# Column sums for two layer norms: fp32 matmuls replaced by bf16 matmuls on bf16 copies

## The edit

The fp32 ring stays for the transposes. Each half is also copied by VectorE into a new bf16 tile (`ab5`, `fb8`), the tile of squares (`sq5`, `sq8`) becomes bf16, and `stats_mms` takes a bf16 column of ones when its data are bf16. The statistics wait for the copy instead of the eviction. The sums are still accumulated in fp32 PSUM.

```diff
@@ -162,6 +162,8 @@
     ones_row_d = nc.inline_tensor(np.ones((1, 128), np.float32), "ones_row")
     neg_row_d = nc.inline_tensor(np.full((1, 128), -1.0, np.float32), "neg_row")
     ones_col_d = nc.inline_tensor(np.ones((128, 1), np.float32), "ones_col")
+    ones_colb_d = nc.inline_tensor(np.ones((128, 1)).astype(ml_dtypes.bfloat16),
+                                   "ones_colb")
     esel = np.zeros((8, 128), np.float32)
     for e in range(8):
         esel[e, 16 * e:16 * (e + 1)] = 2.0
@@ -174,6 +176,7 @@
     ones_row = nc.alloc_sbuf_tensor("ones_row_sb", [1, 128], F32, side="left")
     neg_row = nc.alloc_sbuf_tensor("neg_row_sb", [1, 128], F32, side="left")
     ones_col = nc.alloc_sbuf_tensor("ones_col_sb", [128, 1], F32, side="left")
+    ones_colb = nc.alloc_sbuf_tensor("ones_colb_sb", [128, 1], BF16, side="left")
     esel_sb = nc.alloc_sbuf_tensor("esel_sb", [8, 128], F32, side="left")
     lp_sb = nc.alloc_sbuf_tensor("lp_sb", [128, SC], F32, side="left")
     ndf_sb = nc.alloc_sbuf_tensor("ndf_sb", [128, 6], F32, side="left")
@@ -229,10 +232,11 @@
             st = sb.start_flag(c0, c1)
             plan.append((sb.ap[0:1, c0:c1], rhs, st))
 
-        def fn(eng, plan=plan, oc=ones_col):
+        def fn(eng, plan=plan, oc=ones_col, ocb=ones_colb):
             inst = None
             for (outap, rhs, st) in plan:
-                inst = eng.matmul(outap, oc[:, :], rhs, start=st, stop=True,
+                ones = ocb if rhs.dtype == BF16 else oc
+                inst = eng.matmul(outap, ones[:, :], rhs, start=st, stop=True,
                                   skip_group_check=True)
             return inst
         P.op("tensor", fn, waits, inc=s_t)
@@ -355,6 +359,7 @@
     P.dma("sync", ones_row[:, :], ones_row_d.ap(), [], s_k)
     P.dma("sync", neg_row[:, :], neg_row_d.ap(), [], s_k)
     P.dma("sync", ones_col[:, :], ones_col_d.ap(), [], s_k)
+    P.dma("sync", ones_colb[:, :], ones_colb_d.ap(), [], s_k)
     P.dma("sync", esel_sb[:, :], esel_d.ap(), [], s_k)
     P.dma("sync", lp_sb[:, :], lp_pc, [], s_k)
     P.dma("sync", bb_sb[:, :], bb_pc, [], s_k)
@@ -644,7 +649,8 @@
     WB5 = W_glob
     a1in5 = sbr("a1in5", [128, T_CORE], F32)
     a_ring = sbr("a_ring", [128, 2 * T_CORE], F32)
-    sq5 = sbr("sq5", [128, 2 * 512], F32)
+    sq5 = sbr("sq5", [128, 2 * 512], BF16)
+    ab5 = sbr("ab5", [128, 2 * 512], BF16)
     rtm5 = W_glob[:, 8192:10240].bitcast(F32)
     sc_tmp_flat = sc_tmp.rearrange("m s p t -> (m s) p t")
     pass_in5 = [sc_a1, sc_a1A]
@@ -700,15 +706,19 @@
                     ALU.add), [tm, a1tok] + a_free[wb] + stats_guard5[wb])
                 bank_free[pbi] = [tv]
                 if qp == 1:
+                    tab = V(lambda e, wb=wb, n=n: e.tensor_copy(
+                        ab5[:, n * 512:(n + 1) * 512],
+                        a_ring[:, wb * T_CORE + n * NT: wb * T_CORE + (n + 1) * NT]),
+                        [tv] + sq_free5[n])
                     tsq = S(lambda e, wb=wb, n=n: e.activation(
                         sq5[:, n * 512:(n + 1) * 512],
                         a_ring[:, wb * T_CORE + n * NT: wb * T_CORE + (n + 1) * NT],
                         AF.Square), [tv] + sq_free5[n])
                     pending5[n] = (
                         [(st0, n * NT, (n + 1) * NT,
-                          a_ring[:, wb * T_CORE + n * NT: wb * T_CORE + (n + 1) * NT]),
+                          ab5[:, n * 512:(n + 1) * 512]),
                          (st1, n * NT, (n + 1) * NT,
-                          sq5[:, n * 512:(n + 1) * 512])], [tv, tsq], wb)
+                          sq5[:, n * 512:(n + 1) * 512])], [tab, tsq], wb)
                 ev_toks.append(tv)
             wb_free5[wb] = [ev_toks[-1]]
             a1in_free5 = [ev_toks[-1]]
@@ -884,7 +894,8 @@
     wfm_sb = sbr("wfm_sb", [8, T_CORE], F32)
     hw_sb = sbr("hw_sb", [128, T_CORE], BF16)
     f_ring = sbr("f_ring", [128, 2 * T_CORE], F32)
-    sq8 = sbr("sq8", [128, 2 * 512], F32)
+    sq8 = sbr("sq8", [128, 2 * 512], BF16)
+    fb8 = sbr("fb8", [128, 2 * 512], BF16)
     P.dma("gpsimd", asb8[:, :].rearrange("p (c f) -> p c f", c=HC),
           a_T.rearrange("(c p) f -> p c f", p=128), [], s_k2)
     P.dma("gpsimd", wr8[:, :].rearrange("p (c f) -> p c f", c=HC),
@@ -999,15 +1010,19 @@
                 Pb[pbi][:, :], bb_sb[:, h:h + 1], None, ALU.add),
                 [tm] + f_free[wb] + stats_guard8[wb])
             bank_free[pbi] = [tv]
+            tfb = V(lambda e, wb=wb, n=n: e.tensor_copy(
+                fb8[:, n * 512:(n + 1) * 512],
+                f_ring[:, wb * T_CORE + n * NT: wb * T_CORE + (n + 1) * NT]),
+                [tv] + sq_free8[n])
             tsq = S(lambda e, wb=wb, n=n: e.activation(
                 sq8[:, n * 512:(n + 1) * 512],
                 f_ring[:, wb * T_CORE + n * NT: wb * T_CORE + (n + 1) * NT],
                 AF.Square), [tv] + sq_free8[n])
             pending8[n] = (
                 [(st0, n * NT, (n + 1) * NT,
-                  f_ring[:, wb * T_CORE + n * NT: wb * T_CORE + (n + 1) * NT]),
+                  fb8[:, n * 512:(n + 1) * 512]),
                  (st1, n * NT, (n + 1) * NT,
-                  sq8[:, n * 512:(n + 1) * 512])], [tv, tsq], wb)
+                  sq8[:, n * 512:(n + 1) * 512])], [tfb, tsq], wb)
             ev_toks.append(tv)
         wb_free8[wb] = [ev_toks[-1]]
         tm_evs8 = []
```

## The computation

```python
def _layernorm(x, axis=-1, eps=1e-5):
    m = jnp.mean(x, axis=axis, keepdims=True)
    v = jnp.var(x, axis=axis, keepdims=True)
    return (x - m) / jnp.sqrt(v + eps)

# x: (1, 8192, 4096) fp32
x = x + _layernorm(attn_ref(_layernorm(x)))
x = x + _layernorm(ffn_ref(_layernorm(x)))
# attn_ref ends in: approx_up @ lao.T + sum over 6 of (tmp @ fuse_weight[:, :, idx].T)
#                   + silu(x @ gate.T) * (x @ up.T) @ down.T      (9,984 wide)
# ffn_ref: x @ W_base.T + b_base + lora (8 experts, top 2, rank 16)
```

## Where the time went without the edit

| quantity | value |
|---|---|
| timed runs, median of 2 | 6834.97 us (6699.97 to 6969.98) |
| profiled execution, its own time | 6135.59 us |
| its span on the slowest core | 6134.1 us |
| TensorE matmul busy | 5176.2 us (84%) |
| VectorE busy | 923.5 us (15%) |
| ScalarE busy | 456.5 us (7%) |
| statistics matmuls (line 235), share of the chain that ended last | 4% |
| line 235 on squares, 256 records | 130.7 us busy, mean 592 ns |
| line 235 on the fusion stage's values, 128 records | 65.3 us busy, mean 591 ns |

### Profiler output for the unedited kernel

How to read it: one execution, slowest core, us unless ns; L and a number is a source line. 1 busy time by engine, 2 the same in 40 slices (tenths; PEclk the granted TensorE clock), 3 DMA queues, 4 the chain that set the end, 5 groups by cost and what they waited for, 6 DMA issues and landing times.

```text
span 6134.1 us, 59544 instructions; the slowest of 8 cores (6104.7 to 6134.1 us)
## 1 busy us (share of the span) xinstructions
PE 5176.2 (84%) x23460; PEld 2300.2 (37%) x23460; DVE 923.5 (15%) x1264; ACT 456.5 (7%) x605; POOL 196.7 (3%) x371
## 2 busy tenths in 40 slices
PE   3787999999899999989999999798899710899940
PEld 2333444444344444434444444344333200344410
DVE  5552000011000000110000011011111233111121
ACT  1131000000000000000000000000000033000011
POOL 0000000000000000000000000000000000000000
PEclk8798999999999999999999999899999855899975
DMA  4254444445533334663333366666555634244445
GB/s 111 67 115 82 80 75 77 69 101 124 108 73 79 77 75 104 169 160 76 72 79 77 79 165 170 168 165 153 142 116 116 128 127 163 55 83 83 83 137 219
DMA packets 188017, 675.14 MB, mean 110 GB/s; under 512 B 21082, under 2 KB 86756, under 8 KB 154340
## 3 DMA queue, kind: packets, MB, share of 16 engines
q0 software_dynamic: 60784, 356.60, 32.8%
q1 hardware_dynamic: 126964, 314.73, 14.8%
HBM read 878.97 MB, written 148.90 MB: 168 GB/s over the span
## 4 chain that ended last, share of the span: by engine, by line
PE 78%; DMA 9%; DVE 7%; ACT 3%; issue 2%; SPq 1%; DVEq 0%; ACTq 0%; POOL 0%; POOLq 0%
PE P L219 73%; PE S L235 4%; DMA xraw<-x_in 2%; DMA ft<-sc_f 2%; DMA W_glob<-w_fd_p 1%; ACT dt_sb L525 1%; DVE tmpr L538 1%; DVE tn L439 1%; SPq L63 1%; DVE XL L448 1%; DMA BIG<-sc_tmp 1%; DMA W_glob<-w_fu_p 1%; DVE oring L1073 1%; DVE stc L803 1%; PE P L728 1%
## 5 line engine op out<-in xcount | busy, mean ns | idle before, releaser
L219 PE MATMUL P<-XL,W_glob 128*128 128x512 bf16 x13056 | 2845.3, 381 | 108.4 <-DMA W_glob<-w_fu_p 43.5
L219 PE MATMUL P<-BIG,W_glob 128*128 128x512 bf16 x8576 | 1877.9, 381 | 113.9 <-DMA BIG<-sc_tmp 80.6
L219 PEld LDWEIGHTS P<-XL,W_glob 128*128 128x128 bf16 x13056 | 1275.3, 98 | 1678.6 <-issue 162.5
L219 PEld LDWEIGHTS P<-BIG,W_glob 128*128 128x128 bf16 x8576 | 836.4, 98 | 1155.0 <-issue 170.9
L594 DVE TENSOR_TENSOR BIG<-silu_sb,P 128x512 bf16<-128x512 f32 x156 | 107.3, 688 | 2104.7 <-PE P L219 2104.7
L589 ACT ACTIVATE silu_sb<-P 128x512 f32<-128x512 f32 x156 | 93.1, 597 | 2842.8 <-PE P L219 2842.8
L845 PE MATMUL P<-identb_sb,xlnb 128*128 128x128 bf16 x256 | 34.9, 304 | 298.3 <-DVE xlnb L833 289.2
L696 DVE TENSOR_TENSOR a_ring<-P,a1in 128x512 f32<-128x512 f32 x128 | 88.5, 692 | 833.9 <-PE P L219 418.3
L626 DVE TENSOR_TENSOR a1out<-P,a1in 128x512 f32<-128x512 f32 x128 | 88.5, 692 | 659.7 <-PE P L219 325.5
L703 ACT ACTIVATE sq<-a_ring 128x512 f32<-128x512 f32 x64 | 40.4, 631 | 1352.7 <-DVE a_ring L696 1238.8
L845 PEld LDWEIGHTS P<-identb_sb,xlnb 128*128 128x128 bf16 x256 | 23.4, 132 | 309.6 <-issue 309.5
(11 more groups left out here) (121 smaller groups left out, 1213.1 us busy)
## 6 DMA issues: line engine op xcount, KB each, us to landing
W_glob<-w_fg_p POOLq DMA_DIRECT2D x78, 1024.0 KB, 9.2
W_glob<-w_fu_p POOLq DMA_DIRECT2D x78, 1024.0 KB, 13.7
W_glob<-w_fd_p POOLq DMA_DIRECT2D x96, 832.0 KB, 8.9
W_glob<-w_cat_p POOLq DMA_DIRECT2D x64, 896.0 KB, 9.1
xraw<-x_in SPq DMA_DIRECT2D x16, 2048.0 KB, 14.3
a1in<-sc_a1A SPq DMA_DIRECT2D x64, 512.0 KB, 7.9
W_glob<-w_b_p POOLq DMA_DIRECT2D x32, 1024.0 KB, 9.5
sc_a1A<-a1out SPq DMA_DIRECT2D x32, 512.0 KB, 2.6
```

What stands on the lines that cost most here:

```text
L219: inst = eng.matmul(out, l, r, start=(extra_first_start and i == 0), stop=(i == n - 1), skip_group_check=True)
```

## Measured

The edit saved 1.3% of the run time.

| quantity | before | after |
|---|---|---|
| ratio, after to before | | 0.9874 (95% interval 0.9841 to 0.9906) |
| timed runs, all, median | 6410.94 us (10 runs) | 6146.9 us (11 runs) |
| timed runs, range | 6142.18 to 6969.98 us | 6057.18 to 6841.77 us |
| profiled execution, span | 6134.1 us | 6055.6 us |
| TensorE matmul busy | 5176.2 us | 5015.5 us |

In some executions of either kernel the cores of one die show a lower granted clock and the time is longer (6823.05 us with the cores of one die at 0.80 to 0.81), so the medians don't compare well; the ratio is formed from runs without this. It puts the change at 1.3% faster. The profiled executions have spans of 6134.1 and 6055.6 us, 78.5 us apart, and TensorE's busy time fell by 160.7 us, twice as much.

What follows compares the result with a forecast made beforehand. It took TensorE to bound the kernel where the change acts. Savings of 1.37 + 0.5 = 1.87 us a tile over 64 tiles made 120 us, scaled to 130 us in timed runs, giving 6705 us, range 6500 to 6860 us.

Steps and rivals of the forecast that it cites:

- the level of the time: Whole kernel: timed runs are 11% longer than the profiled execution, so 120 us may become 130 us, about 1.9%, giving 6705 us.
- What bounds the kernel there: Fusion stage and last projection: TensorE, in an unbroken chain of waits and busy for 293.00 of 293 us.
- The mechanism of the second block: Before a tile's transposes: the shortened statistics end at 4618.6, the eviction at 4619.36, so TensorE waits until about 4619.45.
- The size: Both stages: 1.37 + 0.5 = 1.87 us saved a tile, 120 us over 64 tiles.
- the 0.5 us of the second block: Statistics before a tile's transposes: gives back only 0.5 us of 1.37, since TensorE then waits for the eviction.
- The first block's term: First statistics matmuls of a tile: fall from 1.81 to 0.44 us in bf16 and give back 1.37 us.
- The fp32 matmul's price: Statistics on TensorE: two logical fp32 matmuls, traced as four, take 1.81 us; a bf16 matmul of 512 columns takes 0.22 us.
- The casts: VectorE: 128 added copies, at most 0.69 us each, queue behind the eviction in gaps of several us, off the path.
- The load of the running sum: Its wait ends at 4614.72, eviction and copy by 4616.1, before the second group's end near 4616.8: just hidden.
- The slower side: VectorE's queue becomes the path, four 0.69 us operations a tile: adds some 60 us, 6895 us; slower by over 2%: 0.06.

## Looking back

### Why the prediction missed the time and the size, and where its mechanism held

**The main cause of the outcome.** The change took 160.7 us of busy time from TensorE but shortened the span by only 78.5 us, a ratio of 0.9874. A tile has two blocks of statistics matmuls. The first fell from 1.81 to 0.52 us and gave all of it. The second stands between the last group of a tile and the transposes, which need that group's result evicted by VectorE; the way over eviction and handoffs takes 1.57 us, so the second block could give only 0.24 us, and TensorE's idle time ahead of the transposes rose from 6.1 to 73.2 us. With the transposes put behind the next tile's first group, the same bf16 statistics brought 2.57 us a tile instead of 1.48 in the projection, and the kernel to 0.978 of its time; the same move with fp32 statistics brought nothing (1.0033). Leaving the second block out altogether brought nothing over the change either (0.9884).

**The step that failed: the level of the time.** The prediction took the median of the two timed runs of the kernel before, 6834.97 us, as the level, scaled its 120 us up to 130 us with it, and gave 6705 us with a range of 6500 to 6860 us. The kernel after took 6146.9 us in the median of 11 runs, 6057.18 us at best. Eight further runs of the kernel before lay between 6142 and 6587 us, which brought its median down to 6410.94 us, and its profiled execution at 6135.59 us had been at that lower end. The profiled execution was the better level, and the distance of 11% between it and the two timed runs was a warning that these two did not stand for the kernel. Why these two were so long is not on record. The difference itself, 1.3%, lay within 2%, as held likeliest, but it too came out smaller than the 1.9% of the forecast.

**What bounds the kernel there: right.** The prediction said TensorE, from a chain of waits without a break and 293.00 us busy in 293. With the statistics in bf16 and the transposes moved, TensorE again follows TensorE and a tile is 2.57 us shorter, which is what two blocks give.

**The mechanism of the second block: right.** The prediction said that the short block would leave the eviction exposed, and that the second block would give less than the first.

**The size: a third too much, in the terms of the handoffs.** The prediction had 1.87 us a tile and 120 us; measured were 46.8 us / 32 = 1.46 in the projection and 41.7 / 32 = 1.30 in the fusion pass, 88.5 us in all. The term that failed most is the 0.5 us of the second block. It was taken from an eviction that ends at 4619.36 us of the span and a handoff of 0.1 us. The handoff from VectorE to TensorE is 0.35 us, as the chain after shows, and the eight transposes take 1.07 us instead of 1.02 when TensorE has stood still before them. Together the step gives 1.81 + 1.02 - 1.57 - 1.07 = 0.19 us instead of 0.5, which is 20 us over 64 tiles. The number could not be read where it was looked for: before, the transposes began at 4619.96 because the statistics ended there, so the distance from the eviction's end was no handoff but the block's remainder. The first block's term was 1.37 and measured 1.29 (0.52 us for two matmuls, not 2 x 0.22), another 5 us. Of the 6 us that remain, about 3 lie in one tile (see the load below) and under 2 in the other tiles of the fusion pass, which gave 1.43 us each and not 1.48; the rest is not placed.

The page "Perfetto Trace Analysis" of the Trainium skill (section "Per-engine timelines") says that the profiler's end of a VectorE instruction is the moment when it pushes its semaphore, and that the propagation to the other engines comes after it. The trace agrees in kind: on the slowest core of the kernel after, 0.36 us lie between the recorded end of the eviction and the first transpose in 60 of 64 tiles, and 0.25 to 0.53 us in the other four.

**The fp32 matmul's price: right.** An fp32 matmul of 512 columns took 1.81 / 2 = 0.905 us in the chain, a bf16 one 0.22 in the groups. The page "FP8 and Floating Point Precision" of the Trainium skill (section "TensorE Precision Notes") gives four passes through the array for true fp32; the trace agrees with a ratio of 4.1, and shows one fp32 matmul as two records.

**The casts: right.** They were expected off the path at up to 0.69 us each. They took 0.43 us, and made on ScalarE instead of VectorE they left the projection at 537 us and the kernel at 0.9862.

**The load of the running sum: right for all tiles but one.** The prediction had it just hidden, from one tile. In the last but one tile of the fusion pass the load takes 15.4 us on the slowest core, where the median of such loads is 8.2 us; TensorE had waited 2.2 to 3.4 us for it before, and after the change it waits 5.6 to 8.4 us, as less work covers the same load and a cast stands between the two evictions. In the median over the cores that is 4.0 us more, against 1.05 us in an ordinary tile.

**The slower side: did not come.** The forecast's way to a slower kernel was a queue of VectorE that becomes the path with four operations of 0.69 us ahead of the transposes. Only one eviction stands there; outside the one tile with the late load the casts found VectorE idle.

**What stays open.** The unchanged stretch between the two stages was 12.4 us longer in the median over the cores of the profiled execution. It was 434.8 us in the kernel without the second block, which has the same code there, against 433.2 before, so it isn't put down to the change. Why one load of the running sum takes 15 us was not tested.

### What to carry to other kernels

When work is taken out between a producer and an in-order consumer, ask what else ran in its shadow: its gain ends where the longest path beside it, eviction and handoffs, comes to light. Price that path as group end to eviction start, eviction, and eviction end to next start, and take the handoff from a place in the trace where the consumer does wait, not from one where it was busy with something else. If the path would come to light, move the consumer behind other independent work (here the next tile's group) in the same change. And look for the tile whose load is slowest, not only at a typical one: work that covered a load is also work that was taken out.

### What the runs showed of the hardware that was not expected

The way from TensorE over VectorE back to TensorE, for an eviction of 128x512 fp32, was 1.57 us in the fusion pass (0.52 us to the start of the eviction, 0.69 in it, 0.35 to the first transpose), and 1.55 us in the projection, and it was the same there with the casts on ScalarE and with no statistics matmuls beside it.

Idle gaps of 1.05 us in every tile of 17.51 us came with no loss of the granted clock, which was 1.00 over 536 us of the projection: the groups of 33 matmuls took 7.12 and 7.24 us after, 7.12 and 7.23 before. The two longer waits for the late load, 3.44 us before and 6.79 us after, were each followed by a granted clock of 0.50 (1.2 GHz) over the next 5 us: the eight transposes took 1.94 us instead of 1.02 to 1.10, and the group of 28 behind them 7.87 and 7.70 us instead of 6.04 to 6.11.
